# Local attention: score products on 64 rows, even and odd heads side by side, three groups ahead

**Trace summary.** The page is one execution under the profiler, slowest core; times in us unless marked ns, Lnnn a source line. Parts: engine busy times, 40 slices in busy tenths (PEclk is TensorE's granted clock), DMA queues, the critical chain, the costliest instruction groups (busy, mean ns, idle before and its releaser), DMA issues.

```text
span 6871.3 us, 116423 instructions
## 1 busy us (share of the span) xinstructions
PE 6271.9 (91%) x38174; PEld 4901.4 (71%) x38430; DVE 4183.7 (61%) x11135; ACT 3054.3 (44%) x6816; POOL 2416.5 (35%) x2963
## 2 busy tenths in 40 slices
PE   6699999999989999899999989999998999999999
PEld 3477676776867777676776867677676776767677
DVE  4465666566565665666566565655666566565655
ACT  1244445344443544445344453544445354444544
POOL 0124235143332524244143332524334153433514
PEclk7799999999999999999999999999999999999999
DMA  3001011020100101010010100101010010100101
GB/s 116 8 1 51 8 27 32 7 52 1 45 15 12 47 6 46 8 33 26 7 52 1 46 13 20 39 7 45 8 37 23 7 52 1 49 10 23 35 7 48
DMA packets 313080, 183.71 MB, mean 27 GB/s; under 512 B 15252, under 2 KB 310164, under 8 KB 312468
## 3 DMA queue, kind: packets, MB, share of 16 engines
q1 hardware_dynamic: 312468, 176.08, 9.8%
HBM read 165.52 MB, written 10.52 MB: 26 GB/s over the span
## 4 chain that ended last, share of the span: by engine, by line
PE 49%; issue 29%; DVE 16%; POOL 3%; ACT 3%; DVEq 0%; DMA 0%; SPq 0%; ACTq 0%; POOLq 0%
PE bank L801 13%; PE bank L502 6%; PE bank L513 5%; PE bank L766 4%; PE bank L812 3%; PE bank L734 2%; PE bank L830 2%; DVE h_cols L1430 2%; DVE e_cols L1319 2%; PE bank L706 2%; PE bank L653 2%; PE bank L685 2%; DVE ss L1417 1%; DVE sums L1384 1%; DVE o_cols L1439 1%
## 5 line engine op out<-in xcount | busy, mean ns | idle before, releaser
L801 PEld LDWEIGHTS bank<-qk_cols,o_cols 128*128 128x128 f32 x8192 | 955.9, 191 | 162.9 <-issue 161.5
L801 PE MATMUL bank<-qk_cols,o_cols 128*128 128x129 f32 x8192 | 1042.0, 280 | 6.5 <-DVE mx L1579 6.5
L938 ACT ACTIVATE e_cols<-e_cols,mx 128x256 f32<-128x256 f32 (+1 forms) x2048 | 859.6, 477 | 239.1 <-DVE mx L1321 225.9
L1669 POOL TENSOR_TENSOR rstd<-rstd,half 128x2 f32<-128x2 f32 x160 | 112.0, 700 | 2342.6 <-DVE rstd L1275 2342.6
L1722 POOL TENSOR_TENSOR o_cols<-h_cols 128x256 f32<-128x256 f32 x1024 | 621.6, 628 | 739.0 <-DVE h_cols L1530 634.1
L1702 POOL TENSOR_TENSOR h_cols<-h_cols,rotl 128x256 f32<-128x256 f32 x512 | 544.7, 1083 | 801.3 <-DVE h_cols L1430 801.3
L944 ACT COPY e_cols<-bank 128x512 f32<-128x512 f32 (+1 forms) x1152 | 667.1, 579 | 228.3 <-PE bank L692 107.1
L1569 DVE TENSOR_TENSOR e_cols<-bank,third 128x512 f32<-128x512 f32 x512 | 353.7, 691 | 632.4 <-ACT third L1063 632.4
L502 PE MATMUL bank<-w_qkv,F 128*128 128x512 f32 x1536 | 686.6, 597 | 37.0 <-DVE h_cols L1430 25.9
L513 PE MATMUL bank<-F,w_w 128*128 128x256 f32 x2816 | 621.0, 379 | 23.3 <-DVE F L1308 23.3
L513 PEld LDWEIGHTS bank<-F,w_w 128*128 128x128 f32 x2816 | 527.8, 189 | 101.9 <-ACT F L930 30.0
(11 more groups left out here) (236 smaller groups left out, 11427.4 us busy)
## 6 DMA issues: line engine op xcount, KB each, us to landing
qk_cols<-tap_rows SPq DMA_DIRECT2D x512, 260.0 KB, 3.3
xin<-in_x SPq DMA_DIRECT2D x17, 512.0 KB, 4.2
out<-y SPq DMA_DIRECT2D x16, 512.0 KB
w_qkv<-in_L_ffn_wqkv SPq DMA_DIRECT2D x2, 1536.0 KB, 9.3
w_w<-in_w1p SPq DMA_DIRECT2D x2, 1408.0 KB, 13.4
ctxT<-in_ctxT SPq DMA_DIRECT2D x16, 154.0 KB, 4.1
tap_rows<-F SPq DMA_DIRECT2D x4, 514.0 KB, 7.8
w_w<-in_w2p SPq DMA_DIRECT2D x2, 768.0 KB, 12.0
```

The source lines that it names most:

```text
L801: last = mm(b[:, lo:lo + P + 1], S4[:, (u + 1) % DR, n, jt, :], band[:, (u + 1) % BR, n, jt:jt + P + 1][:, ::-1], start=j == 0 and jt == 0 ...
L938: last = f(e, e, ACT.Exp, bias=mx[:, u % ER, g:g + 1], scale=sign)
```

**Old kernel.**

- time, median of 3 (lowest to highest): 6866.36 us (6863.81 to 6868.26)
- profiled execution, its own time / span: 6873.42 us / 6871.3 us
- TensorE matmul busy: 6271.9 us (91%), 38174 instructions
- TensorE weight load busy: 4901.4 us (71%)
- VectorE busy: 4183.7 us (61%)
- ScalarE busy: 3054.3 us (44%)
- GpSimd busy: 2416.5 us (35%)
- chain that ended last: TensorE 49%, issue 29%, VectorE 16%, GpSimd 3%, ScalarE 3%
- score products of the local layers, L685: 2048 matmul records, two for each product

**Reference program.**

```python
def _layer(x, wqkv, qs, ksc, wo, ...):            # run DEPTH = 2 times
    qkv = shift_token(x) @ wqkv
    q, k, v = jnp.split(qkv, 3, axis=-1)           # to heads: (b, 8, n, 64)
    q = l2norm(q) * qs
    k = l2norm(k) * ksc
    q, k = rotary_xpos(q, k)
    o = local_attention(q, k, v)
    ...
def local_attention(q, k, v):                      # window 128, own block and the one before
    ...
    sim = jnp.einsum('bhwid,bhwjd->bhwij', bq, bk)
    mask = (i < j) | (i > j + WINDOW) | (j == -1)
    sim = jnp.where(mask, -jnp.finfo(sim.dtype).max, sim)
    attn = jax.nn.softmax(sim, axis=-1)
    out = jnp.einsum('bhwij,bhwjd->bhwid', attn, bv)
    return out.reshape(b, h, n, d)
```

**Change tried.** Groups 2n and 2n + 1, which hold even and odd heads of the same tiles, are made together: for each pair of heads one product over partitions 0 to 63 into the first bank and one over partitions 64 to 127 into the second, in turn. The keys are kept once, in one copy, and the table `upper` goes. A pair of groups is issued at each odd u, for u + 3 and u + 4, behind the transposes of u; the groups 0 to 3 and the turn of tile 2 stand ahead of the loop; the turn of tile 3 comes at u = 0. The two turns are taken by ScalarE at u = 0 and 2 instead of 1 and 3.

```diff
@@ the buffers
-        KT2 = [carve(qk_cols, 4 * NT * P, [P, 4, NT * P]), carve(o_cols, NT * INNER, [P, 4, NT * P])]
+        KT2 = carve(qk_cols, 4 * NT * P, [P, 4, NT * P])
@@ TensorE
+                        def local_scores(n):
+
+                            t, g = LOCAL[n]
+                            if g == 0:
+                                held(qkT_ready, it, l * 2 * NT + 2 * t + 1)
+                            heads, tiles = local_groups(t)[g][1:]
+                            w = P * len(tiles)
+                            for i, h in enumerate(heads):
+                                for par in range(2):
+                                    key = ("s2", l, n + par)
+                                    b = take(key, (e2_ready, l * len(LOCAL) + n + par)) if i == 0 else bank_of(key)
+                                    rows = slice(HD2 * par, HD2 * par + HD2)
+                                    last = mm(b[:, i * w:(i + 1) * w], QT2[rows, h // 2, t * P:(t + 1) * P],
+                                              KT2[rows, h // 2, tiles[0] * P:tiles[0] * P + w], start=True, stop=True)
+                                    if i == len(heads) - 1:
+                                        last.then_inc(full_of(key), 1)
+
+                        local_scores(0)
+                        turn_qk(NT - 2)
+                        local_scores(2)
+                        for u in range(len(LOCAL) + 1):
-                        for u in range(-LAG2, len(LOCAL) + 1):
...
-                            if u + LAG2 < len(LOCAL):
-                                t, g = LOCAL[u + LAG2]
-                                if g == 0:
-                                    pe.wait_ge(qkT_ready, due(qkT_ready, it, l * 2 * NT + 2 * t + 1))
-                                b = take(("s2", l, u + LAG2), (e2_ready, l * len(LOCAL) + u + LAG2))
-                                par, heads, tiles = local_groups(t)[g]
-                                w = P * len(tiles)
-                                for i, h in enumerate(heads):
-                                    last = mm(b[:, i * w:(i + 1) * w], QT2[:, h // 2, t * P:(t + 1) * P],
-                                              KT2[par][:, h // 2, tiles[0] * P:tiles[0] * P + w], start=True, stop=True)
-                                last.then_inc(full_of(("s2", l, u + LAG2)), 1)
                             if 0 <= u < len(LOCAL):
...
-                            if u in (0, 2):
-                                turn_qk(NT - 2 + u // 2)
+                            if u % 2 == 1 and u + 3 < len(LOCAL):
+                                local_scores(u + 3)
+
+                            if u == 0:
+                                turn_qk(NT - 1)
                             if u >= 1:
@@ ScalarE
-                            for par in range(2):
-                                last = f(KT2[par][:, :, t * P:(t + 1) * P], b[:, :].rearrange("p (h t) -> p h t", h=4), ACT.Copy, scale=W["upper"][:, par:par + 1])
-                            last.then_inc(qkT_ready, 1)
+                            copy(KT2[:, :, t * P:(t + 1) * P], b[:, :].rearrange("p (h t) -> p h t", h=4)).then_inc(qkT_ready, 1)
...
-                            if u in (1, 3):
+                            if u in (0, 2):
                                 turn_qk(NT - 2 + u // 2)
```

More of the change, by code:

```diff
@@ L133, in bass_cross_local_conv_mix_kernel @@
         weight("head_rows", [P, HK], a["head_rows"])
-        weight("upper", [P, 2], a["upper"])
         rot = weight("rot", [P, 2, 4, HD2], a["rot"])
```

**Predicted.** TensorE was taken to bound the local layers: 2.4 us a layer from wide pairs plus some 0.5 us from waits at the start, 2.9 us x 32 = 93 us, giving 6775 us, range 6715 to 6840.

**After the run.** Run time went down by 0.56%.

The changed kernel takes 6826.42 us (median of 5, 6822.92 to 6834.09) against 6867.51 us of the kernel before (median of 5, 6863.81 to 6868.26): a ratio of 0.9944, 95% interval 0.9929 to 0.9958. It is 41 us faster, less than half of the 93 us that were forecast. The mean granted clock of TensorE is 0.954 in both profiled executions.

A forecast was written before the change was run, and what follows sets the result against it.

The forecast's parts named there:

- What leaves TensorE there shortens the layer: Inside a local layer TensorE sets the pace, busy 20.56 of 21.00 us, so work taken off it shortens each of 32 layers.
- The narrow groups save nothing, a wide pair saves 0.8 us: Score products: streams overlap, loads do not; a wide pair falls from 1.76 to about 0.96 us, narrow groups stay.
- the forecast's floor of 0.12 us a load: Score products: every fresh load of 128 weight columns costs about 0.12 us, whatever streams.
- its other case: Score products: loads on separate rows overlap too, narrow groups gain about 0.5 us a pair, saving nears 130 us.
- The single key copy and the earlier scores take 0.5 us from the waits at the start: Start of a local layer: one key copy and earlier scores cut TensorE's waits by some 0.5 us a layer.
- One wide pair lies where TensorE waits anyway: Local layer: one of four wide pairs saves nothing, leaving 3 x 0.8 = 2.4 us a layer.
- The rival of the prediction: 64-row products do not overlap and tile 3's turn costs about 0.5 us a layer: 6882 us; slower had chance 0.07.

**Why the gain was real but less than half of the forecast.**

The forecast was 6775 us, in a range of 6715 to 6840. The measured 6826.42 us lies inside the range, but 41 us came off and not 93. Two parts of a layer are told apart: the start, from the first score product to the first product with the values (13.6 and 12.7 us in the two layers of a step), and the stretch behind it, up to the last group's product with the values (24.5 us). A pair is two score groups, even and odd heads, made side by side; a wide pair has 256 keys a product, a narrow one 128. A layer has four wide and two narrow pairs.

**The main cause.** The shorter products took 185 us off TensorE's busy time (445 to 260 us in the score products), and the kernel gained 41 us, because VectorE's program order holds the stretch as soon as TensorE is quicker. With the new order and the old, long products the stretch took 24.8 us; with the short ones 24.5 us, although TensorE had 2.1 us less to do in it. The time came back as waits for exponentials: 0.62 and 0.54 us in the layer looked at. Moving only VectorE's masks one group ahead of its head outputs (its scaling of the finished outputs) removed these waits, cut the stretch to 22.7 us and the kernel to 6804.58 us from 6826.42. A run the other way fits: with 0.54 us more of TensorE work in a narrow pair of the stretch it took 24.5 us as before.

**"What leaves TensorE there shortens the layer": the step that failed.** It was read from TensorE being busy 20.56 of 21.00 us while VectorE was busy 13.79. Busy shares say who is full, not who comes next. VectorE had a third of its time free and still came late, since its next instruction was the head outputs, which wait for the values; it stood idle for 3.48 us, the last 1.9 of them with the scores of two groups ready in the banks. The program of the kernel before shows this order already: L1460 to L1468 put the head outputs of a tile ahead of the next mask. The forecast counted three wide pairs at 0.8 us here, 2.4 us a layer; 0.3 to 0.4 us of 2.1 arrived.

**"The narrow groups save nothing, a wide pair saves 0.8 us": the overlap was there, the narrow pair mis-sized.** A wide pair takes 1.06 us to the next start, against 2 x 0.92; it saves 0.78, as forecast. A narrow pair takes 1.10 us against 1.98 and saves 0.88 where nothing was forecast, since weight loads on separate row halves overlap too: 16 records in 1.10 us are 0.07 us each, and the forecast's floor of 0.12 us a load does not hold across halves. The forecast had this as its other case, with 0.5 us a narrow pair and nearly 130 us in all; the case came true and the 130 us did not. The Trainium skill, TensorEngine Tiling (Array Packing), Key Properties, says that different tiles can load weights and multiply in parallel; the trace agrees, with 16 records in 1.10 us. Shortening by 64 rows alone is no gain: in the old order, one group at a time, a wide group took 1.06 us and not 0.92, and that kernel took 7060.39 us. Had every pair's saving arrived, four wide and two narrow would have given 4.9 us a layer, 156 us. So the size of the products' saving was put too low, and the total still came out too high.

**"The single key copy and the earlier scores take 0.5 us from the waits at the start": no.** The wait of 2.27 us for the second key copy went, and 2.20 us for VectorE to finish with the bank of the last keys, and 1.23 us for GpSimd in the turn of tile 2 (the transposes of its queries and keys), took its place. In the start of the layer looked at (2511 to 2524 us) VectorE was busy 11.57 of 13.00 us, TensorE 9.56 at a mean clock of 0.74. It is tempting to call the wait for the bank the lost gain. It isn't: with that bank set free the kernel took 6931.91 us and the start 13.5 us, and with the wait filled by 1.9 us of idle products, which brought the next groups back to full clock, 6849.81 us, with a new wait of 1.46 us for VectorE and a start of 13.3 and 12.7 us.

**"One wide pair lies where TensorE waits anyway": right as a count, but not all that stands there.** Groups 0 to 3, one narrow and one wide pair, stand in the start. The transposes of group 1 begin 10.8 us after the first score product before and 10.7 after in the layer looked at. The next wide pair, groups 4 and 5, was done at 2524.5 and its first mask came at 2527.55.

**The rival of the prediction** was no overlap at all, with the turn of tile 3 holding TensorE, 6882 us. Its first half is out by the pairs' 1.06 us. The turn of tile 3 ahead of the transposes of group 1 is no loss on the whole: with pairs but the turns where they were, TensorE waited 81.4 us for banks and the kernel took 7121.83 us.

**What the clock did.** TensorE's granted clock was 1.00 or 0.50 at any time. Between the kernel before and the changed one it explains nothing: 632 and 628 us at the lower clock. Between the experiments it is large enough for most: where TensorE is what all wait for, half of the added time at 0.50 is lost. It was 219 us more there with the bank set free, which took about 105 us more than the changed kernel; 481 more with the old turns, which took 295 more; 343 more than the kernel before with 64 rows alone, which took 195 more. Why the clock fell for longer in one order than in another is not settled; that it did is in the rows. It also means that the 22 us of the earlier masks say too little of what the waits cost: 1.8 us a layer, 59 us, left the stretch, and some 40 us, by the same estimate, were lost at the lower clock.

**What is left open.** The gain of 41 us does not split cleanly. With the new order and the old, long products the kernel took 6847.80 us in the median of ten, which would give half of the gain to the order. But those ten times run from 6818.19 to 6868.88 us with the granted clock. At a mean clock of 0.953 it took 6866.98 and 6868.88 us, the changed kernel 6822.92 to 6831.52: some 40 us for the shorter products. At 0.956 it took 6849 to 6851 us, the kernel before 6857.98 to 6864.65: some 12 us for the order. The two add up to more than 41 us, since the changed kernel stood at a slightly lower clock than the kernel before. Whether the order by itself moves the clock is not known. In the profiled executions at that clock only 11 us of the products' gain lie in the stretches; most of the rest lies in the starts of the second layers, 12.7 against 14.2 us, and what shortened those was not tested. The single key copy was not run by itself.

**What to carry to other kernels.**

Before counting on a shorter product of the fullest engine, follow one piece of work through the engines that come next and ask what each has to do in its own program order before it may take that piece; an engine that is idle a third of the time can still be the next limit. Products on half of the rows are worth it only in pairs on separate halves into separate banks, and then the weight loads overlap as well. Look at the granted clock of each stretch after every reordering: here three other arrangements of much the same work took 105 to 295 us more. And before two medians are split into shares, put each run's time beside its granted clock.

**What the runs showed of the hardware that was not expected.**

- Two halves overlap without strict turns. With two wide products, four records, of the even half issued before four of the odd half, the pair took 1.07 us, as in turns (1.06). With eight before eight, the narrow pair took 1.64 us, against 1.10 in turns and about 2.18 for two single groups of 1.09.
- A product on 64 rows is slower by itself than one on 128: 1.06 against 0.92 us for a wide group of four records at clock 1.00, one group at a time between other work.
- TensorE's granted clock can stay at 0.50 while TensorE is busy without a gap. With 64 rows alone, 12.00 of 12.00 us were busy in three stretches in a row at 0.50, after a start with 9.19 of 12.00 us busy at a mean of 0.67; the clock came back after 54.6 us. In another layer of the same run, with the same instructions in the same order, all was at 1.00 from 12 us on; the stretch behind the start took 51 us in the first layer and 29.3 in layers like the second. The Trainium skill, TensorE: Matmul & The Clock Gate, What's actually happening, says that activity releases the throttle; by that rule a TensorE without a gap would be back at full clock. The measurement decides: busy time, as the profile counts it, did not bring it back here. No run tells what would have.
